# First attention block: two masks ahead of the key heads, two score strips right behind them, and values copied ahead of the other batch's norm

## The edit

The first block gets a program of its own, `first_scores`. It writes masks 0 and 1 as soon as the transposed tokens and the queries have been read out of their banks, issues strips 0 and 1 as soon as the key heads are ready, then masks 2 and 3 (the latter when the values have been read out of bank 3), then strips 2 and 3. On VectorE, the copy of batch 0's values moves from behind the half steps to right behind its key heads, ahead of the last norm of batch 1. The other three blocks keep their order.

```diff
 (VectorE; project_values itself is only moved up in the file)
         if first == (1, DEPTH):
             project_keys(0)
+            project_values(0)
         if second:
             queries_reciprocal(*second)
             keys_reciprocal(*second)
...
-    project_values(0)
     for t in (SELF, CROSS):
         for b in range(B):
             attention(b, t)
 (TensorE)
+    def first_scores(b):
+
+        def base(r):
+            pe.matmul(m.banks[b][:, r, :], m.ident_bf[:, :], m.mask[:, :, :], start=True, stop=False, skip_group_check=True)
+
+        def strip(r):
+            rows = slice(STRIP * r, STRIP * r + STRIP)
+            pe.matmul(m.banks[b][:, r, :], m.qT[b][rows, :], m.kT_heads[SELF][b][rows, :, :], start=False, stop=True,
+                      skip_group_check=True).then_inc(s.S_done[b], 1)
+
+        pe.wait_ge(s.mask_set, 2)
+        pe.wait_ge(s.ident_bf_set, 2)
+        pe.wait_ge(s.xT_ready[b], SELF + 1)
+        base(0)
+        pe.wait_ge(s.qT_ready[b], SELF + 1)
+        base(1)
+        pe.wait_ge(s.kT_ready, b + 1)
+        strip(0)
+        strip(1)
+        base(2)
+        pe.wait_ge(s.v_ready, b + 1)
+        base(3)
+        strip(2)
+        strip(3)
...
     keep_warm(1, 3, 2)
-    score_bases(0, SELF)
-    scores(0, SELF)
+    first_scores(0)
     keep_warm(1, 3, 4)
```

More of the change, by code:

```diff
@@ L463, in project_keys, with project_values @@
                                  spread(m.col[:, C_HEAD:C_HEAD + HS], P), ALU.add, ALU.mult).then_inc(s.kT_ready, 1)
+    def project_values(b):
+        dve.wait_ge(s.aV_done, b + 1)
+        dve.wait_ge(s.rows_in, 16)
+        dve.wait_ge(s.ones_set, 4 * B)
+        dve.tensor_tensor(m.v[SELF][b][:, :, 0:DH], tile(b, 3).rearrange("p (h d) -> p h d", d=DH),
+                          m.row[:, R_BV, :].rearrange("p (h d) -> p h d", d=DH), ALU.add).then_inc(s.v_ready, 1)
     norm(0, 0)
@@ L535, in block_norm @@
         layer_norm(b, t, tile(b, 1), m.yn)
[L537 to L542, removed]
     def forward_moments(b, f):
```

## What the kernel has to compute

```python
q = (q_in @ wq + bq).reshape(b, s, H, DH).transpose(0, 2, 1, 3)
k = (kv_in @ wk + bk).reshape(b, s, H, DH).transpose(0, 2, 1, 3)
v = (kv_in @ wv + bv).reshape(b, s, H, DH).transpose(0, 2, 1, 3)
scores = jnp.einsum('bhqd,bhkd->bhqk', q, k) / np.sqrt(DH).astype(np.float32)
if causal:
    mask = jnp.tril(jnp.ones((s, s), dtype=bool))
    scores = jnp.where(mask, scores, -jnp.inf)
attn = jax.nn.softmax(scores, axis=-1)
out = jnp.einsum('bhqk,bhkd->bhqd', attn, v)
```

## The kernel as it stood

| what | value |
|---|---|
| time, median of 3 runs | 106.18 us (106.12 to 106.64) |
| profiled execution, span of its slowest core | 107.3 us |
| spans of its other cores | 103.9 to 104.7 us |
| TensorE matmul busy | 87.3 us, 81% |
| VectorE busy | 60.9 us, 57% |
| ScalarE busy | 62.5 us, 58% |
| GpSimd busy | 33.6 us, 31% |
| mean granted clock of TensorE, by core | 0.986 to 1.000 |

### Profiler output for the unedited kernel

The page is one execution under the profiler, slowest core; times in us unless marked ns, Lnnn a source line. Parts: engine busy times, 40 slices in busy tenths (PEclk is TensorE's granted clock), DMA queues, the critical chain, the costliest instruction groups (busy, mean ns, idle before and its releaser), DMA issues.

```text
span 107.3 us, 1956 instructions; the slowest of 8 cores (103.9 to 107.3 us)
## 1 busy us (share of the span) xinstructions
PE 87.3 (81%) x641; PEld 63.6 (59%) x641; DVE 60.9 (57%) x210; ACT 62.5 (58%) x220; POOL 33.6 (31%) x89
## 2 busy tenths in 40 slices
PE   5999998888988888888597997796796689798720
PEld 3477976576676766767255735554554469497710
DVE  1154367666776667764467439728928905517662
ACT  3605276466775667545049829959958983545510
POOL 6462234156241444333800001400500501652510
PEclk9999999999999999999999999999999999999997
DMA  1378999600000000000000000000000000000001
GB/s 23 131 218 196 250 256 272 269 9 9 3 0 0 0 0 0 6 0 0 0 0 0 6 0 0 0 3 3 0 6 0 0 0 0 0 0 6 0 0 49
DMA packets 1894, 4.60 MB, mean 43 GB/s; under 512 B 214, under 2 KB 860, under 8 KB 1884
## 3 DMA queue, kind: packets, MB, share of 16 engines
q1 hardware_dynamic: 1728, 4.21, 14.1%
q10 hardware_dynamic: 156, 0.27, 0.8%
HBM read 4.34 MB, written 0.13 MB: 42 GB/s over the span
## 4 chain that ended last, share of the span: by engine, by line
PE 55%; DVE 21%; ACT 11%; issue 5%; POOL 3%; DMA 3%; DVEq 0%; POOLq 0%
PE psum L807 18%; PE psum L804 8%; PE psum L855 5%; ACT ek L633 4%; PE psum L960 4%; PE psum L979 4%; DVE hT L418 4%; DMA own<-in_own 3%; ACT prob L728 3%; DVE nkmax L423 3%; PE psum L988 3%; POOL rstd L349 3%; PE psum L812 3%; PE psum L1023 3%; DVE stats L497 2%
## 5 line engine op out<-in xcount | busy, mean ns | idle before, releaser
L728 ACT ACTIVATE prob<-psum,negmax 128x128 f32<-128x128 f32 x64 | 17.3, 399 | 4.7 <-DVE negmax L512 4.5
L349 POOL TENSOR_TENSOR rstd<-mv,minus_half 128x1 f32<-128x1 f32 x9 | 5.0, 552 | 34.0 <-DVE mv L499 34.0
L512 DVE TENSOR_REDUCE negmax<-psum 128x4 f32<-128x512 f32 x16 | 10.3, 677 | 9.3 <-PE psum L960 9.3
L812 PE MATMUL psum<-fill 128*128 128x256 bf16 x67 | 12.1, 334 | 1.5 <-DVE fill L386 1.2
L275 POOL TENSOR_TENSOR rstd<-var,minus_half 128x1 f32<-128x1 f32 x12 | 6.6, 550 | 19.0 <-DVE var L403 19.0
L633 ACT ACTIVATE ek<-psum,nkmax 128x128 f32<-128x128 f32 x12 | 4.4, 368 | 13.5 <-DVE nkmax L423 13.5
L966 PE MATMUL psum<-ident,prob 128*128 128x128 f32 x64 | 9.9, 278 | 1.2 <-ACT prob L728 1.1
L812 PEld LDWEIGHTS psum<-fill 128*128 128x128 bf16 x67 | 7.7, 118 | 4.8 <-DVE fill L386 1.2
L966 PEld LDWEIGHTS psum<-ident,prob 128*128 128x128 f32 x64 | 7.2, 141 | 2.7 <-ACT prob L728 2.7
L418 DVE TENSOR_SCALAR hT<-psum,own 128x128 f32<-128x128 f32 x12 | 4.9, 410 | 6.7 <-PE psum L804 6.7
L807 PE MATMUL psum<-w_layer,hT 128*128 128x128 f32 x24 | 6.2, 342 | 2.8 <-DVE hT L418 2.8
(11 more groups left out here) (132 smaller groups left out, 199.4 us busy)
## 6 DMA issues: line engine op xcount, KB each, us to landing
w<-in_w SPq DMA_DIRECT2D x2, 512.0 KB, 13.7
row<-in_rows SPq DMA_DIRECT2D x1, 896.0 KB, 12.8
w_layer<-in_w_layer SPq DMA_DIRECT2D x1, 768.0 KB, 9.2
w_layer<-in_w_layer SPq DMA_DIRECT2D x2, 256.0 KB, 4.1
w_att<-in_w_att SPq DMA_DIRECT2D x1, 512.0 KB, 10.5
w_layer<-in_w_layer ACTq DMA_DIRECT2D x1, 256.0 KB, 3.5
context<-in_context SPq DMA_DIRECT2D x1, 128.0 KB, 4.0
out<-result SPq DMA_DIRECT2D x2, 64.0 KB, 1.6
```

The lines of the kernel that those rows point to most:

```text
L349: pool.tensor_tensor(m.rstd2[b][:, :], m.mv[b][:, 1:2], m.minus_half[:, :], ALU.pow).then_inc(s.rstd2_done[b], 1)
L512: dve.tensor_reduce(m.negmax[b][:, HS * r:HS * r + HS], m.banks[b][:, r, :].rearrange("p (j n) -> p j n", j=HS), AX.X, ALU.max, negate=Tru ...
L728: last = act.activation(m.prob[b][:, h, :], m.banks[b][:, r, P * j:P * j + P], ACT.Exp, bias=m.negmax[b][:, h:h + 1])
L812: pe.matmul(m.banks[b][:, bank, 2 * P:], m.fill[:, 0:P], m.fill[:, 0:2 * P], start=True, stop=True)
```

## Timing with the edit

The kernel now needs 1.1% less time.

The changed kernel took 105.13 us (median of 4 runs, 104.98 to 105.15), against 106.21 us for the kernel before (median of 4 runs, 106.12 to 106.64). The ratio is 0.989, 95% interval 0.9864 to 0.9915: 1.08 us faster.

A forecast was written before the change was run, and what follows sets the result against it. The bound was the chain of waits from batch 0's key heads through ScalarE's exponentials; of their 1.6 us lead, 0.5 to 0.9 us would be kept, 0.7 likeliest, giving 105.5 us, range 104.9 to 106.2.

The forecast's parts named there:

- The front of the sum: Hand-over into the first attention block: first maximum near 52.9 us instead of 54.50, exponentials near 53.6, about 1.6 us sooner.
- The first pair of strips: TensorE after the key heads: 0.85 us, masks 0.5, second pair 1.0; warming matmuls start near 54.1 instead of 54.42.
- The first transposes: TensorE behind the warming matmuls: start 0.3 us sooner; before the change they waited only briefly for probabilities.
- The pace behind the fills: Transposes almost back to back: groups at 56.1, 56.75, 57.45 and 58.8 us, weighted values near 59.4 instead of 60.19.
- The lead held up by the fills: ScalarE's lead waits behind 1.92 us of warming matmuls ending near 56.0 to 56.1; 0.3 us arrives at the first transposes.
- harmless shift of the other batch's norm: VectorE: the values' earlier place delays only the other batch's norm, which has microseconds of room.
- The condition of the slower outcome: Both pairs take 1.14 us, masks and hand-overs between: warming matmuls end about 0.5 us later, time 106.8 us; slower 0.08.

## Review

### Why the prediction was right on the outcome and too small in the gain

Positions in this part are microseconds after the start of the batch-0 key heads, and "fills" are the sixteen warming matmuls between the last score strips and the first transposes.

**The main cause.** The kernel became 1.08 us faster (106.21 to 105.13 us, ratio 0.989 [0.9864, 0.9915]) because two of the four masks, and the time spent waiting for the values' copy, no longer stand between the key heads and the first score strip of the first attention block. Before, the first strip started at 2.35 us, ScalarE's exponentials at 4.24, and three of the four groups of transposes waited for ScalarE. With two masks ahead and the values' copy ahead alone, the four strips kept in one group, the strips started at 1.30, all behind them came 1.05 us sooner (weighted values at 8.15 us instead of 9.20), and the kernel took 105.15 us. Splitting the strips into two pairs puts ScalarE another 0.55 us ahead but takes a second 1.06 us in TensorE's queue. The transposes then no longer wait for ScalarE, but behind fills that end where they ended before (5.33 us, before 5.35). The weighted values start at 8.05: the split adds 0.10 us there and no measurable time. A kernel with the split and without the masks ahead was not run.

**The outcome.** The forecast was 105.5 us, within 104.9 to 106.2, faster more likely than not. The measured 105.13 us lies in that range, on the forecast side; the gain was 1.08 us where 0.7 was forecast.

**The front of the sum was right.** The forecast set the first maximum at about 52.9 us and the exponentials at 53.6 us on a core where the key heads start at 50.99, that is 1.91 and 2.61 us after them. Measured were 1.92 and 2.64, against 3.51 and 4.24 before.

**The first pair of strips was priced too low.** The forecast gave TensorE 0.85 us for the first pair before the next mask and 1.0 us for the second pair before the fills, and so had the fills start about 0.3 us sooner than before. In the trace each pair runs 1.13 us, and the next matmul starts 1.06 us after the pair's start:

```profile
49.01 0.30 PEld L960 LDWEIGHTS psum<-kT_heads,qT 32*128 32x128 f32 x4 [0.64 <-DVE kT_heads L462]
```

The next mask's weight load came only after 0.76 us in which TensorE loaded none. Two strips cost TensorE what four do (1.13 and 1.14 us), because they run side by side: each strip is two matmul passes of about 0.6 us, the first passes of both strips of a pair start together, the second passes start 0.53 us later, and the eight passes of four strips fit into 1.14 us. A split into pairs pays that time twice. The fills therefore started at 3.41 us, before at 3.43. The Trainium skill, "TensorEngine Tiling (Array Packing)", section "Key Properties", says that tiles of the array operate independently; the trace agrees, by 1.13 us for two strips and 1.14 for four. The same section of the Trainium skill says that a change of the tiling mode drains the engine. The next full-array mask starts 0.53 us behind the pair's second pass, as far as that pass stands behind the first, so no cost of the change by itself shows at this place.

**The first transposes came as forecast, by luck.** They were forecast 0.3 us sooner, because the fills would end sooner. They came 0.27 us sooner (5.17 us, before 5.44), but the fills ended only 0.02 us sooner. The forecast took the wait of the first transposes for ScalarE as brief; in the profile before, their weight loads waited 0.37 us for the probabilities, and this wait was gone.

**The pace behind the fills was priced too high.** The forecast counted 0.65 to 0.7 us for each of the first two groups of four transposes, and about 3.3 us from the first transposes to the weighted values. But 0.65 us is what a group takes from its first start to its last end, and its tail overlaps the next group. Once ScalarE was ahead, the first two groups took 1.04 us together, the third started 0.98 us after the first (forecast 1.35), and the whole stretch took 2.88 us (8.05 - 5.17), where before it took 3.76 (9.20 - 5.44) with a wait for ScalarE at three of four groups. Behind the third group the forecast held (1.90 us to the weighted values, forecast 1.95). The first two groups were mis-sized by about 0.4 us, and this is the reason why 1.15 us arrived at the weighted values where the forecast's positions gave 0.8 and its sum 0.7.

**The lead held up by the fills was right, and shown.** The forecast said that ScalarE's lead of 1.6 us is held up behind the fills. Their end moved even less than it said (5.33 against 5.35 us). With eight of them left out the weighted values started at 7.60 us, which is the whole 1.60 us, and the kernel took 104.47 us (0.9829 [0.9787, 0.9871]). With the strips in one group the same eight matmuls were worth nothing: 105.04 and 105.11 us against 105.15, and TensorE waited 0.96 us for the first probabilities. So the early pair is worth little in the changed kernel only because these fills stand behind it.

**What the forecast did not see: the values' copy.** It called the copy's move a harmless shift of the other batch's norm. In the new order that holds: with the copy put back the kernel took 104.86 us (0.9881 [0.9853, 0.9909]) and the weighted values started at 8.06. In the old order, though, all four masks wait for this copy, and the move alone brought the weighted values forward by 0.40 us and the time to 105.72 us (0.995 [0.9921, 0.9979]). The masks ahead alone, with strips in one group and the copy at its old place, brought 0.70 us and 105.56 us. Copy and masks together, in one group, make 1.05 us at the weighted values, close to their sum of 1.10.

**The condition of the slower outcome came true, the outcome did not.** The forecast had the time slower, at 106.8 us, if both pairs of strips ran their full 1.14 us one behind the other, so that the fills would end 0.5 us later. Both pairs did (1.13 each). The fills still ended no later than before, since the second pair started at 2.35 us, exactly where the single group of four had started: the two masks taken ahead and the wait for the values had freed as much as the extra pair cost. By the forecast's own terms two pairs of 1.14 us and 0.5 us of masks make the fills start only 0.1 us later, so the 0.5 us needed 0.4 us of hand-overs that no row shows.

### What to carry to other kernels

Before crediting a split to the engine that starts earlier, compare it with the plain shift: here the split gave ScalarE 1.60 us of lead and the undivided form 1.05, and the time differed by 0.02 us, because the next reader stood in TensorE's queue behind fixed work. After reordering, look again at filler work that was sized for the old waits; here half of it now cost 0.45 us at the weighted values (0.66 us between the medians of the times), and in the undivided form nothing. And charge a group of pipelined matmuls by the distance between starts in a stretch without waits, not by its length from first start to last end.

### What the runs showed of the hardware

Two strips of 32 rows and 512 f32 columns on different rows of the array took 1.13 us, four took 1.14 us. The next full-array matmul started 1.06 us after the first strip's start with two strips, and 1.07 or 1.08 us with four. VectorE's first maximum started 1.15 or 1.16 us after the first strip in both cases. Taking half of the warming matmuls out of this stretch did not lower TensorE's granted clock: it was 1.00, that is 2.4 GHz, in each stretch between 50 and 62 us on all eight cores, and on the slowest core TensorE was busy for 11.21 of those 12 us all the same.
